# Row maxima turned by VectorE in 32x32 blocks and placed through DRAM, in a two-layer attention kernel

**Trace summary.** One profiled execution on the slowest core, in us unless ns is written; L12 is line 12 of the kernel. 1 busy time (PEld: TensorE's weight loads), 2 busy tenths in 40 slices (PEclk: granted clock), 3 DMA queues, 4 the chain that ended last, 5 costly groups with the idle time before them and its releaser, 6 DMA issues.

```text
span 727.0 us, 15935 instructions
## 1 busy us (share of the span) xinstructions
PE 670.6 (92%) x6448; PEld 211.5 (29%) x6448; DVE 657.2 (90%) x777; ACT 594.3 (82%) x1127; POOL 165.3 (23%) x129
## 2 busy tenths in 40 slices
PE   4598989999999989999999989999999999999992
PEld 1231223223222324323222234332322233223332
DVE  2968989999999996899999997699999999999567
ACT  4445979999999777879999967688999999999880
POOL 4757000000001144855000113939000110000000
PEclk9655999999999999999999999999999999999997
DMA  3525210111112201015112311014311311110031
GB/s 106 184 87 182 81 45 31 58 45 42 53 47 80 75 30 45 29 42 206 58 45 85 79 45 42 16 45 154 115 53 47 109 52 46 51 48 8 14 85 29
DMA packets 28121, 48.96 MB, mean 67 GB/s; under 512 B 5013, under 2 KB 9141, under 8 KB 28049
## 3 DMA queue, kind: packets, MB, share of 16 engines
q1 hardware_dynamic: 24128, 34.92, 14.9%
q0 software_dynamic: 3920, 13.04, 5.3%
HBM read 31.38 MB, written 16.11 MB: 65 GB/s over the span
## 4 chain that ended last, share of the span: by engine, by line
DVE 65%; PE 28%; issue 3%; ACT 2%; DMA 1%; POOL 0%; SPq 0%; DVEq 0%; ACTq 0%
DVE NM L833 56%; PE PV L524 10%; PE RG L504 6%; PE MX L444 5%; DVE NS L845 1%; PE MX L597 1%; ACT PT L706 1%; DVE RDEN L1043 1%; DVE stats L926 1%; PE RG L635 1%; DMA X<-x 1%; DVE Z L1064 1%; DVE NS L847 1%; DMA ON<-head_sums 1%; PE MX L608 1%
## 5 line engine op out<-in xcount | busy, mean ns | idle before, releaser
L706 ACT ACTIVATE PT<-RG 128x512 f32<-128x512 f32 x1024 | 553.6, 597 | 76.2 <-PE RG L504 63.1
L833 DVE TENSOR_REDUCE NM<-MX 128x1 f32<-128x1024 f32 x512 | 586.3, 1212 | 27.0 <-PE MX L444 26.8
L524 PE MATMUL PV<-PT,VA 128*27 128x256 f32 (+2 forms) x4096 | 324.2, 391 | 0.1
L504 PE MATMUL RG<-QD,KD 50*128 50x512 bf16 x1024 | 220.1, 391 | 3.3 <-ACT PT L706 2.0
L444 PE MATMUL MX<-KD,QD 48*128 48x512 bf16 x992 | 199.8, 390 | 15.9 <-DVE NM L833 12.6
L524 PEld LDWEIGHTS PV<-PT,VA 128*27 128x27 f32 (+2 forms) x4096 | 75.9, 102 | 152.9 <-ACT PT L706 106.7
L504 PEld LDWEIGHTS RG<-QD,KD 50*128 50x128 bf16 x1024 | 54.7, 93 | 219.1 <-ACT PT L706 185.0
L444 PEld LDWEIGHTS MX<-KD,QD 48*128 48x128 bf16 x992 | 49.0, 94 | 69.4 <-DVE NM L833 29.2
L1177 POOL DMA_DIRECT2D ON<-head_sums x6 | 3.3, 549 | 276.1 <-DMA head_sums<-E 217.1
L1125 POOL TENSOR_TENSOR RN<-N,half_neg 128x64 f32<-128x64 f32 x4 | 42.2, 10562 | 7.9 <-ACT N L746 7.9
L444 PE MATMUL MX<-FK,FQ 24*128 24x512 bf16 x32 | 10.7, 562 | 9.1 <-DMA FK<-KB 6.0
(11 more groups left out here) (141 smaller groups left out, 281.4 us busy)
## 6 DMA issues: line engine op xcount, KB each, us to landing
QD<-q_parts SPq DMA_DIRECT2D x128, 96.0 KB
KD<-k_parts SPq DMA_DIRECT2D x128, 96.0 KB
q_parts<-QB POOLq DMA_DIRECT2D x9, 256.0 KB, 3.2
q_parts<-QB POOLq DMA_DIRECT2D x3, 768.0 KB, 7.9
k_parts<-KB POOLq DMA_DIRECT2D x9, 256.0 KB, 4.1
k_parts<-KB POOLq DMA_DIRECT2D x3, 768.0 KB, 6.2
QD<-NB SPq DMA_DIRECT2D x128, 2.0 KB
head_sums<-E SPq DMA_DIRECT2D x32, 54.0 KB
```

The source lines that it names most:

```text
L504: nc.tensor.matmul(bank(place), KD[rows, i, hh, s * 128:(s + 1) * 128], QD[rows, i, hh, half * HALF:(half + 1) * HALF], start=True, stop=T ...
L524: last = nc.tensor.matmul(PV[32 * g:32 * g + VROW * n, here], VA[:, v:v + VROW * n], PT[:, step % PT_STEPS, j, here], start=(p == first an ...
L706: nc.scalar.activation(PT[:, step % PT_STEPS, j, :], bank(place), ACT.Exp).then_inc(exp_done, 1)
L833: nc.vector.tensor_reduce(NM[:, pm % 2, c:c + 1], double("unit", pm, qt, hh), AX.X, ALU.max, negate=True)\
```

**Starting point.**

| what | value |
|---|---|
| time, median of 3 runs (lowest, highest) | 727.58 us (726.57, 728.01) |
| profiled execution: its own time, span in the trace | 728.94 us, 727.0 us |
| busy TensorE, VectorE, ScalarE | 670.6, 657.2, 594.3 us |
| mean granted clock of TensorE | 0.958 |
| reductions NM<-MX on VectorE, line 833 | 586.3 us busy, 26.8 us idle in 25 waits for MX |
| exponentials PT<-RG on ScalarE, line 706 | 553.6 us busy |
| copies NB<-RG, line 722; turns RG<-IDB,NS, line 490 | 7.9 us; 7.1 us |
| stores q_parts<-QB of 256 KB | 3.2 us from issue to landing |
| share of the chain that ended last: VectorE, TensorE | 65%, 28% |

**Computes.**

```python
w = jnp.einsum('bshd,bzhd->bhsz', q, k)          # layer 1; layer 2 has the same form with normed queries
w = w / jnp.sqrt(jnp.float32(DV))
w = jax.nn.softmax(w, axis=-1)                   # exp(w - max over z) / sum
vw = jnp.einsum('bhsz,bzhd->bshd', w, v)
```

**Patch.** The turn leaves TensorE and ScalarE. VectorE turns NS inside blocks of 32x32, so that partition 32q+c holds column c for 32 queries; one DMA stores it to DRAM in query order, and after that has landed, two DMAs each load two rows of QD. NS has another order of columns, so that the two parts of one head lie side by side. The maxima run three steps ahead throughout; before, it was three in the first pairs and then four. The ring holds scores alone, and one semaphore wait takes the place of the wait for the turn.

```diff
-AHEAD = 4
-FIRST_AHEAD = 3
-FIRST_STEPS = {0: (1,) * TILES, 1: (1, 1, 1, 1, 1, 1, 2, 1)}
+AHEAD = 3
 ...
 def units(p, s):
-    return [(p + ahead, qt, hh) for ahead, qt in due(p, s) for hh in range(2) if p + ahead < ALL_PAIRS]
+    pm, qt = later(p + 1, s, AHEAD)
+    return [(pm, qt, hh) for hh in range(2) if pm < ALL_PAIRS]
 ...
-        NB = sb("NB", [4 * TILES, 2, 128], BF16)
+        NB = sb("NB", [128, 2, 4 * TILES], BF16)
 ...
                 sp.wait_ge(nm_ready, p + 1)
+                sp.dma_start(shifts[p % 2].rearrange("a (t q r) -> q a t r", t=TILES, q=4), NB[:, p % 2, :])\
+                  .then_inc(sh_stored[p % 2], 16)
+                sp.wait_ge(sh_stored[p % 2], 16 * (p // 2 + 1))
                 for hh in range(2):
-                    for part in range(2):
-                        r, n = 64 * hh + CROWS + part, 2 * TILES * part + TILES * hh
-                        sp.dma_start(QD[r:r + 1, i, hh, :], NB[n:n + TILES, p % 2, :]).then_inc(ld_shift[i], 16)
+                    at = 64 * hh + CROWS
+                    sp.dma_start(QD[at:at + 2, i, hh, :], shifts[p % 2, 2 * hh:2 * hh + 2]).then_inc(ld_shift[i], 16)
 ...
-            def turn(p):
-
-                pe.wait_ge(ns_ready, p + 1)
-                place = turn_at(p)
-                wait_bank(place)
-                nc.tensor.transpose(bank(place)[0:4 * TILES].bitcast(BF16)[:, 0:128], NS[:, p % 2, :], IDB[:, :])\
-                  .then_inc(ring_full, 1)
 ...
-            def take_turn(p):
-
-                act.wait_ge(ring_full, turn_at(p) + 1)
-                if p >= 2:
-
-                    act.wait_ge(ld_shift[(p - 2) % BUFS], 64 * ((p - 2) // BUFS + 1))
-                nc.scalar.copy(NB[:, p % 2, :], bank(turn_at(p))[0:4 * TILES].bitcast(BF16)[:, 0:128])\
-                  .then_inc(nm_ready, 1)
 ...
+                first, second = (NS[:, u, :].rearrange("p (h a t) -> p h a t", h=2, a=2)[:, :, part, :] for part in range(2))
+                maxima = NM[:, u, :].rearrange("p (h t) -> p h t", h=2)
+                nc.vector.tensor_copy(first, maxima).then_inc(ns_first, 1)
+                dve.wait_ge(ns_first, pm + 1)
+                nc.vector.tensor_tensor(second, maxima, first, ALU.subtract).then_inc(ns_ready, 1)
+                dve.wait_ge(ns_ready, pm + 1)
                 if pm >= 2:
-                    dve.wait_ge(ring_full, turn_at(pm - 2) + 1)
-                nc.vector.tensor_copy(NS[:, u, 0:2 * TILES], NM[:, u, :]).then_inc(ns_first, 1)
-                dve.wait_ge(ns_first, pm + 1)
-                nc.vector.tensor_tensor(NS[:, u, 2 * TILES:], NM[:, u, :], NS[:, u, 0:2 * TILES], ALU.subtract)\
-                  .then_inc(ns_ready, 1)
+
+                    dve.wait_ge(sh_stored[u], 16 * (pm // 2))
+                nc.vector.transpose(NB[:, u, :], NS[:, u, :]).then_inc(nm_ready, 1)
```

More of the change, by code:

```diff
@@ L85, in later @@
     return (p + (s + steps) // TILES, (s + steps) % TILES)
-def turn_step(p):
-    return 6 if p == 0 else 5
 def score_at(p, s, j):
[L95 to L119, removed]
+    return 4 * (TILES * p + s) + j
 def units(p, s):
-    return [(p + ahead, qt, hh) for ahead, qt in due(p, s) for hh in range(2) if p + ahead < ALL_PAIRS]
+    pm, qt = later(p + 1, s, AHEAD)
+    return [(pm, qt, hh) for hh in range(2) if pm < ALL_PAIRS]
 HOLDS = [("unit", 0, qt, hh) for qt in range(TILES) for hh in range(2)]
-HOLDS += [("unit", 1, qt, hh) for qt in range(FIRST_AHEAD) for hh in range(2)]
+HOLDS += [("unit", 1, qt, hh) for qt in range(AHEAD) for hh in range(2)]
 for _p in range(ALL_PAIRS):
@@ L138, with moe_attention_program @@
 EXTRAS = sorted(EXTRA)
-def moe_attention_program(nc, x, wmat, wcol, wrow, out, qc, kc, os_, rs_):
+def moe_attention_program(nc, x, wmat, wcol, wrow, out, qc, kc, os_, rs_, shifts):
     ctx = ExitStack()
@@ L157, in moe_attention_program @@
         row = {n: R[:, a:b] for n, (a, b) in R_COLS.items()}
-        IDB = sb("IDB", [128, 128], BF16)
         qbias = sb("qbias", [128, 1])
@@ L248, in moe_attention_program @@
         va_zero, ones_ready = sem("va_zero"), sem("ones_ready")
-        ident_ready = sem("ident_ready")
         ld_queries = sem("ld_queries")
@@ L256, in moe_attention_program @@
         ld_parts = [sem(f"ld_parts{i}") for i in range(BUFS)]
+        sh_stored = [sem(f"sh_stored{u}") for u in range(2)]
         ld_shift = [sem(f"ld_shift{i}") for i in range(BUFS)]
@@ L478, in wait_bank @@
                     return
[L479 to L483, removed]
-            def turn(p):
-                pe.wait_ge(ns_ready, p + 1)
-                place = turn_at(p)
-                wait_bank(place)
-                nc.tensor.transpose(bank(place)[0:4 * TILES].bitcast(BF16)[:, 0:128], NS[:, p % 2, :], IDB[:, :])\
-                  .then_inc(ring_full, 1)
+                pe.wait_ge(exp_done, place - RING + 1)
             def scores(p, s, j):
@@ L498, in scores @@
                         pe.wait_ge(ld_parts[0], 128)
-                    pe.wait_ge(ld_shift[i], 64 * (p // BUFS + 1))
+                    pe.wait_ge(ld_shift[i], 32 * (p // BUFS + 1))
                 half, hh = j // 2, j % 2
@@ L556, in pair @@
                     few = units(p, s)
-                    if s == turn_step(p) and p + 1 < ALL_PAIRS:
-                        turn(p + 1)
                     scores(p, s, 0)
@@ L665, in _ @@
                     tile(kind, g, n, first_bank[kind, g, n]).then_inc(first_full, 1)
-            pe.wait_ge(ident_ready, 1)
-            turn(0)
-            for qt in range(FIRST_AHEAD):
+            for qt in range(AHEAD):
                 for hh in range(2):
@@ L698, in pair @@
                     step = TILES * p + s
-                    if s == turn_step(p) and p + 1 < ALL_PAIRS:
-                        take_turn(p + 1)
                     for j in range(4):
@@ L819, in _ @@
                     second(kind, 1, n)
-            take_turn(0)
             for p in range(ALL_PAIRS):
@@ L1003, in _ @@
             nc.vector.tensor_scalar(w["q1"], w["q1"], DH ** -0.5, None, ALU.mult).then_inc(scaled, 1)
-            nc.vector.tensor_copy(IDB[:, :], w["ident"]).then_inc(ident_ready, 1)
             dve.wait_ge(scaled, 2)
@@ L1277 @@
     args.append(nc.dram_tensor("reciprocals", (SEGMENTS * H, S), F32).ap())
+    args.append(nc.dram_tensor("shift_rows", (2, 4, S), BF16).ap())
     moe_attention_program(nc, *args)
```

**Effect.** New time over old: 1.0056, so slower.

The changed kernel is slower: 732.47 us, the median of 20 executions (728.9 to 738.08), against 728.72 us (723.64 to 732.57) of 20 of the kernel before; the ratio is 1.0056, with a 95% interval of 1.0036 to 1.0075. The profiled execution took 730.35 us, its span is 728.6 us (before 728.94 and 727.0), so the two profiles differ by 1.6 us and the medians by 3.8.

The account below looks back on a forecast made before the run. VectorE was taken to bound pairs without layer work. +5 us for its new instruction, -2 us in layer-work pairs and -2 us at the end gave +1 to +2 us; with few small stalls, 730.0 us, range 726 to 740.

Parts of the forecast that it names:

- VectorE bounds the pairs; the new instruction costs 0.2 us in some 26 of them, 5 us.: In pairs without layer work VectorE is busy throughout, about 18.6 us; its added instruction costs 0.2 us, +5 us in all.
- The ring place and the ScalarE copy give nothing in these pairs.: In pairs without layer work, taking the turn off ScalarE and TensorE (0.24 us copy, one ring place) gains nothing.
- The freed engines give 2 us back in the layer-work pairs.: In four to six pairs where layer work holds the maxima up, the freed turn gives back some 0.5 us: -2 us.
- One step fewer after the last reduction, -2 us.: At the end, one lookahead step fewer is left to TensorE and ScalarE: four exponentials, 2.0 us, so -2 us.
- The shifts come through DRAM just in time.: Between cast and next pair's first score, the new chain takes 5.4 to 6.2 us; VectorE starves only after 6.4.
- The stall of 1.4 us in every pair: If each DRAM transfer took 3.2 us, the shifts' chain would take 7.8 us and stall every pair by 1.4 us.
- The sum, 730.0 us.: Whole kernel: +1 to +2 us if the shifts arrive in time; 730.0 us with some tenths of stall in few pairs.

**Why the prediction was right, and where a step of it missed.**

The change made the kernel slower, 732.47 us against 728.72, as forecast (730.0 us, range 726 to 740). The main cause is VectorE's new instruction: VectorE runs without a gap in pairs without layer work, so its turn of the maxima lengthened each from 18.52 to 18.74 us, in some 26 pairs 5.7 us. With that instruction alone left out, the kernel took 725.05 us, where the changed kernel beside it took 730.35 and the kernel before 728.58. A second cause stands beside it, which the prediction did not have: in the layer work VectorE's split of the maxima (its cast and subtraction) meets a long GpSimd instruction and is held up. With one wait added, so that GpSimd starts that instruction only behind VectorE's turn, the kernel took 726.14 us. Against both stands what the shorter lookahead gives back, some 4 us. Without the turn the change would have gained (ratio 0.9959, interval 0.9929 to 0.999); without the meeting it would have been level within the noise (0.9983, 0.9951 to 1.0015).

- *VectorE bounds the pairs; the new instruction costs 0.2 us in some 26 of them, 5 us.* Right: 0.22 us in 26 pairs, 5.7 us.
- *The ring place and the ScalarE copy give nothing in these pairs.* Right. Without the turn on VectorE and without that on TensorE and ScalarE, a pair took 18.52 us, exactly as before; in the changed kernel ScalarE's idle time before its exponentials grew from 76.2 to 89.2 us.
- *The freed engines give 2 us back in the layer-work pairs.* This is the step that failed. The ten pairs from 10 to 15 and 18 to 23 took 5.3 us more (227.3 to 232.7), of which some 1.3 are the new instruction (six pairs of 0.22 us; four wait for layer work anyway). With a lookahead of three the split falls one step later, and VectorE's subtraction started 0.04 us behind a GpSimd subtraction of 2.13 us and took 2.12 us instead of 0.17; TensorE ran dry for 2.37 us, went on at half clock for nearly 7 us, and starved VectorE three times more. The two pairs behind such a meeting took 22.8 us each (21.5 in some executions); with GpSimd made to wait 0.68 us they took 18.74, and the ten pairs 224.5 us, 2.8 less than before. How much of these 2.8 us comes from the freed engines is not shown, as the shorter lookahead and the delayed casts of the kernel before are in them too. The trace of before had a hint: five of its casts took 1.05 to 1.26 us where the others took 0.17. The Trainium skill, "SBUF — State Buffer", section "Who interferes with whom", says that a VectorE instruction with two SBUF inputs contends with a GpSimd instruction that reads SBUF, and the page's section "Summary: rules for kernel authors" that the second of the two to issue is blocked until the first finishes. The trace agrees: 2.12 us of one beside 2.13 us of the other, ending together within 0.03 us.
- *One step fewer after the last reduction, -2 us.* Right: 45.4 us from the last cast to the end, before 47.7. The prediction left out a second gain of the same size: the kernel before took 20.90 us for the pair in which its lookahead grows (TensorE runs dry, falls to half clock, VectorE starves), now 18.74. With the lookahead of four put back, this pair took 20.81 us and the end 47.4.
- *The shifts come through DRAM just in time.* Right: 2.80 us from the store's issue to the loads', and the first score, 6.1 us after the cast, waited for no DMA. The stall of 1.4 us in every pair did not come.
- *The sum, 730.0 us.* The profiles differ by 1.6 us, as the sum said (+1 to +2), but that is luck. The layer work, put at -2 us, cost 4.0 beyond the new instruction; the growing step, not in the sum, gave some 2 back; and the start up to the cast of pair 1 was 3.45 us shorter in this execution (72.66 us, before 76.11), while three others of the changed kernel took 74.95 to 76.02 us for it. The medians differ by 3.8 us, and the measured one lies 2.5 us above the 730.0 forecast. The changed kernel has places at which an execution falls to half clock or not: in a profile of 735.07 us four such places were together 5.7 us longer than in one of 729.63, and all other pairs were alike within 0.2 us. Why a given execution takes them is not settled; no profile of a long execution of the kernel before was there to compare.

**What to carry to other kernels.**

Work moved off engines with room onto the one that runs without gaps was paid in full here, small as it is: 0.2 us once a pair was the larger part of this loss, and the room it made elsewhere became idle time. When a change shifts *when* a small instruction of the bounding engine runs, look in the trace for what another engine does at that moment: a few casts at seven times their usual duration are the mark of such a meeting, and a wait on the engine that is off the path removes it. A shorter lookahead can be a gain, as it leaves less work behind the last step of the bounding engine, as long as the data still arrive in time.

**What the runs showed of the hardware that was not expected.**

- A block of 2 us on VectorE cost 4.1 us: behind TensorE's idle stretch of 2.37 us the granted clock stood at 1.2 GHz for nearly 7 us, in which VectorE waited for maxima three times more. In two other executions the clock stayed low for half of that behind the same idle stretch, and the cost was 2.8 us (pairs of 21.53 and 21.56 us against 18.74).
- A shorter idle stretch had no fixed outcome. With the lookahead put back to four steps, TensorE stood idle for 1.50 us at one meeting and the clock fell, and for 1.51 us at the other and it stayed at 2.4 GHz; with 0.58 us in the kernel before it stayed there too.
- A cast, which reads one tile alone, was held up like the subtraction: in the kernel before, five casts took 1.05 to 1.26 us instead of 0.17, and each ended 0.03 us behind a two-input GpSimd instruction that had begun 0.9 to 1.4 us ahead of it.
- A store of 128 partitions of 64 bytes from SBUF to DRAM let the loads of its four rows of 2 KB be issued 2.80 us behind its own issue, and the rows were used 5.4 us after that issue without a wait.
- The turn of 128x32 bf16 values in 32x32 blocks took 0.21 us on VectorE, little more than a cast of half as many (0.17 us).
